# Earlier transfers and an earlier, spread preparation in the last attention unit, and reciprocals nine steps behind a group

## The edit

Four things move. In the last unit the fetches for the passes go from steps 24 to 34 to steps 2 to 10, and the loads of the first block's sums and reciprocals get steps 13 and 15. The first block's preparation goes from steps 28 to 54 to steps 20 to 47. The products with W_o go from steps 38 to 41 to 28 to 31. In every unit the reciprocals of a group's sums, and their store, go from 16 to 9 steps behind the group's last tile. No arithmetic is added or taken away.

```diff
--- before.py
+++ after.py
@@ -109,7 +109,7 @@
             rounds += 1
             self.add("o_copy", c + self.LATE, (g, rounds))
             self.add("ctx_store", c + 5, (g,))
-            self.add("inv_store", c + 16, (g,))
+            self.add("inv_store", c + 9, (g,))
         self.n = len(self.tiles)
         self.rounds = rounds
         self.masked = masked
@@ -658,12 +658,12 @@
         N, G = ST.n, GROUPS
         SENDS = GH
         LAST_GROUP = (UNITS - 1, G - 1)
-        FETCH = 24
 
         APPLY, TURN_LOW, COMPOSE, APPLY_DOWN, TURN_UP = -41, -28, -24, -22, -8
         SUMS = (-32, -22, -15)
         DOWN_STORE, UP_STORE = -24, 2
-        FIRST_TURN = 52
+        FIRST_TURN = 44
+        CONVERT = 27, 29, 34, 36
 
         def units(eng, step):
 
@@ -703,29 +703,32 @@
             for z in range(2):
                 ones_rows(k, sp, z)
 
-            def fetch_for_passes(i):
-                if i == 0:
+            def fetch_for_passes(s):
+
+                if s == 2:
                     sp.wait_ge(values_ready, UNITS)
+                    sp.dma_start(k.wo_raw[:], w.W_o.rearrange("(t p) n -> p t n", p=P)).then_inc(k.wo_loaded, 16)
+                elif s == 3:
+                    sp.dma_start(k.x_all[:, 0], k.x_tiles[0]).then_inc(k.x_zero, 16)
+                elif 4 <= s < 8:
+                    if s == 4:
+                        sp.wait_ge(k.matrix_stored, 16 * 2)
+                    dram, raw = k.pieces[s - 4][:2]
+                    sp.dma_start(raw, dram).then_inc(k.weights_loaded[s - 4], 16)
+                elif 8 <= s < 7 + NBLK:
+                    sp.dma_start(k.x_all[:, s - 7], k.x_tiles[s - 7]).then_inc(k.x_first, 16)
+                elif s == 13:
                     for z in range(2):
                         sp.wait_ge(ctx_stored[z], 16 * ((G // 2) * (UNITS - 1) + (z == 0)))
+                    k.load_sums(sp, 0)
+                elif s == 15:
+                    for z in range(2):
                         sp.wait_ge(inv_stored[z], 16 * ((G // 2) * (UNITS - 1) + (z == 0)))
-                    k.load_sums(sp, 0)
                     k.load_inverse(sp, 0)
-                elif i == 1:
-                    sp.dma_start(k.wo_raw[:], w.W_o.rearrange("(t p) n -> p t n", p=P)).then_inc(k.wo_loaded, 16)
-                elif i == 2:
-                    sp.dma_start(k.x_all[:, 0], k.x_tiles[0]).then_inc(k.x_zero, 16)
-                elif i < 7:
-                    if i == 3:
-                        sp.wait_ge(k.matrix_stored, 16 * 2)
-                    dram, raw = k.pieces[i - 3][:2]
-                    sp.dma_start(raw, dram).then_inc(k.weights_loaded[i - 3], 16)
-                elif i == 7:
+                elif s == 24:
                     sp.wait_ge(ctx_stored[1], 16 * ((G // 2) * (UNITS - 1) + 1))
                     k.load_sums(sp, 1)
-                else:
-                    sp.dma_start(k.x_all[:, i - 7], k.x_tiles[i - 7]).then_inc(k.x_first, 16)
-                if i == 7 + NBLK - 1:
+                elif s == 30:
                     sp.wait_ge(k.scaled, 1)
                     sp.wait_ge(inv_stored[1], 16 * ((G // 2) * (UNITS - 1) + 1))
                     k.load_inverse(sp, 1)
@@ -764,8 +767,8 @@
                     sp.wait_ge(inv_ready, G * v + g + 1)
                     apart(sp)
                     sp.dma_start(k.inv[v, g], inv_sums[:, g % 2]).then_inc(inv_stored[g % 2], 16)
-                if u == UNITS - 1 and FETCH <= s < FETCH + 7 + NBLK:
-                    fetch_for_passes(s - FETCH)
+                if u == UNITS - 1:
+                    fetch_for_passes(s)
                 if u == 0 and s == DOWN_STORE:
                     sp.wait_ge(down_copied, 4)
                     sp.dma_start(k.down_dram, k.down_matrix[:]).then_inc(k.matrix_stored, 16)
@@ -798,11 +801,11 @@
                 return ins
 
             def first_block(s):
-                if s == FETCH + 4:
+                if s == 20:
                     k.normalise(pool, 0)
-                elif s == FETCH + 8:
+                elif s == 22:
                     k.add_bias(pool, 0)
-                elif s == 46:
+                elif s == 39:
                     k.inverse_std(pool, 1, 0)
 
             def step(u, z, s, before, after):
@@ -864,27 +867,27 @@
 
             def first_block(s):
 
-                if s == FETCH + 9:
+                if s == 24:
                     dve.wait_ge(k.wo_loaded, 16)
                     dve.wait_ge(peak_ready, N * UNITS)
                     dve.tensor_copy(k.wo_half[0][:], k.wo_raw[:]).then_inc(k.wo_high, 1)
                     dve.wait_ge(k.wo_high, 1)
                     dve.tensor_tensor(k.wo_half[1][:], k.wo_raw[:], k.wo_half[0][:], ALU.subtract).then_inc(k.wo_low, 1)
-                elif s == FETCH + 10:
+                elif s == 25:
                     dve.wait_ge(k.scaled, 1)
                     dve.tensor_copy(k.first_context[0][:], k.num[:, 0]).then_inc(k.copied_a, 1)
                     dve.wait_ge(k.copied_a, 1)
                     dve.tensor_tensor(k.first_context[1][:], k.num[:, 0], k.first_context[0][:], ALU.subtract)\
                         .then_inc(k.low_a, 1)
-                elif s in (FETCH + 12, FETCH + 14, FETCH + 16, FETCH + 18):
-                    i = (s - FETCH - 12) // 2
+                elif s in CONVERT:
+                    i = CONVERT.index(s)
                     _, raw, high, low = k.pieces[i]
                     dve.wait_ge(k.weights_loaded[i], 16)
                     dve.wait_ge(score_ready, 2 * N * (UNITS - 1))
                     dve.tensor_copy(high, raw).then_inc(k.weights_high, 1)
                     dve.wait_ge(k.weights_high, i + 1)
                     dve.tensor_tensor(low, raw, high, ALU.subtract).then_inc(k.weights_low, 1)
-                elif s == 44:
+                elif s == 32:
                     dve.wait_ge(k.w_ready, 1)
                     dve.wait_ge(k.biased, 1)
                     for a in range(2):
@@ -897,14 +900,14 @@
                     dve.wait_ge(k.stat_step[1], TT)
                     for a in range(TT):
                         dve.bn_aggr(k.mean_var[:, 1, a], k.stats[:, 1, a]).then_inc(k.stats_done[1], 1)
-                elif s == 48:
+                elif s == 41:
                     dve.wait_ge(k.rstd_done[1], 1)
                     dve.wait_ge(k.stats_done[1], TT)
                     for a in range(TT):
                         ins = dve.tensor_scalar(k.first_xn[:, a], k.x_mid_first[:, a], k.mean_var[:, 1, a, 0:1],
                                                 k.rstd[:, 1, a:a + 1], ALU.subtract, ALU.mult)
                     ins.then_inc(k.xn_done[1], 1)
-                elif s == FIRST_TURN + 2:
+                elif s == FIRST_TURN + 3:
                     dve.wait_ge(k.turn_b, 1)
                     for c in range(CT):
                         dve.tensor_copy(k.x_t[0][:, c], p_turn[:, c]).then_inc(k.copied_b, 1)
@@ -1094,8 +1097,8 @@
                     last.then_inc(round_done, 1)
 
             def first_block(s):
-                if 38 <= s < 38 + TT:
-                    a = s - 38
+                if 28 <= s < 28 + TT:
+                    a = s - 28
                     if a == 0:
                         pe.wait_ge(k.wo_low, 1)
                         pe.wait_ge(k.low_a, 1)
```

## The program it belongs to

```python
x = x + attn_a(layernorm(x), W_q, W_k, W_v, W_o, b_o)    # 16 heads of 16, 2048 rows, causal softmax
x = x + ffn(layernorm(x), W_exp, b_exp, up_weights, up_bias, down_weights, W_con, b_con, down_bias)
x = x + attn_b(layernorm(x), time_decay, ..., Wk, Wv, Wr, Wo)
x = x + ffn(layernorm(x), ...)
# attn_a: softmax(q @ k.T / 4, causal) @ v per head, heads joined, then ctx @ W_o + b_o
# x is (4, 2048, 256) in float32; the feed-forward is 256 -> 1024 -> gelu -> 256
```

## The kernel as it stood

| | before |
|---|---|
| median of 3 runs | 732.11 us (728.7 to 748.08) |
| the profiled execution's own time | 723.2 us |
| its span, slowest core | 720.4 us |
| TensorE busy | 647.3 us (90%) |
| VectorE busy | 542.9 us (75%) |
| ScalarE busy | 433.9 us (60%) |
| GpSimd busy | 170.2 us (24%) |
| DMA | 46.76 MB, mean 65 GB/s |

### Its profile

One profiled execution on the slowest core, in us unless ns is written; L12 is line 12 of the kernel. 1 busy time (PEld: TensorE's weight loads), 2 busy tenths in 40 slices (PEclk: granted clock), 3 DMA queues, 4 the chain that ended last, 5 costly groups with the idle time before them and its releaser, 6 DMA issues. The chain is left out here.

```text
span 720.4 us, 13085 instructions; the slowest of 8 cores (712.1 to 720.4 us)
## 1 busy us (share of the span) xinstructions
PE 647.3 (90%) x4964; PEld 380.6 (53%) x4964; DVE 542.9 (75%) x735; ACT 433.9 (60%) x815; POOL 170.2 (24%) x328
## 2 busy tenths in 40 slices
PE   1789798899999999999999999879899799897987
PEld 1677343434434444344444444233588788686957
DVE  4795499988999989999998999291076787766632
ACT  2554148377788877888878888849536151633141
POOL 1450134211202222013121031270632322202020
PEclk9889799999999999999999999979899999998989
DMA  6959811192000840007400000660110000000000
GB/s 192 292 183 202 205 42 59 21 200 48 3 17 3 135 91 4 17 2 123 102 4 19 1 18 32 172 186 25 55 56 24 1 0 1 1 1 0 1 30 29
DMA packets 26214, 46.76 MB, mean 65 GB/s; under 512 B 7272, under 2 KB 13544, under 8 KB 24488
## 3 DMA queue, kind: packets, MB, share of 16 engines
q1 hardware_dynamic: 25288, 42.99, 24.6%
q10 hardware_dynamic: 864, 2.95, 1.3%
HBM read 29.54 MB, written 15.86 MB: 63 GB/s over the span
## 5 line engine op out<-in xcount | busy, mean ns | idle before, releaser
L989 ACT ACTIVATE prob<-p_score 128x512 f32<-128x512 f32 x510 | 277.1, 611 | 74.0 <-PE p_score L1013 65.5
L854 DVE TENSOR_REDUCE part_max<-p_peak 128x2 f32<-128x1024 f32 x224 | 267.5, 1216 | 27.3 <-PE p_peak L1047 25.0
L1047 PE MATMUL p_peak<-k_op,q_op 48*128 48x512 f32 (+3 forms) x640 | 195.6, 424 | 0.0
L1013 PE MATMUL p_score<-q_op,k_op 50*128 50x512 f32 (+3 forms) x601 | 189.4, 408 | 3.6 <-DVE part_max L854 1.5
L1075 PE MATMUL p_out<-prob,v_op 128*32 128x256 f32 (+3 forms) x2008 | 166.7, 410 | 0.9 <-ACT o_t L995 0.4
L1013 PEld LDWEIGHTS p_score<-q_op,k_op 50*128 50x128 f32 x601 | 87.6, 186 | 97.0 <-DVE part_max L854 49.9
L796 POOL TENSOR_SCALAR_AFFINE_SELECT prob<-prob 128x256 f32<-128x256 f32 (+1 forms) x112 | 52.0, 481 | 193.0 <-ACT prob L989 193.0
L1047 PEld LDWEIGHTS p_peak<-k_op,q_op 48*128 48x128 f32 x640 | 88.0, 187 | 14.2 <-issue 13.8
L1075 PEld LDWEIGHTS p_out<-prob,v_op 128*32 128x32 f32 x2008 | 41.3, 108 | 75.2 <-issue 39.3
L1758 PE MATMUL d_h<-x_t,up_half 128*128 128x512 f32 x288 | 74.4, 418 | 4.8 <-PEq L612 2.7
L1771 PE MATMUL d_y<-down_half,d_hidden 128*128 128x256 f32 x576 | 75.3, 292 | 3.6 <-DVE d_hidden L1497 3.6
(11 more groups left out here) (169 smaller groups left out, 677.1 us busy)
## 6 DMA issues: line engine op xcount, KB each, us to landing
q_op<-q_parts SPq DMA_DIRECT2D x18, 256.0 KB, 8.6
k_op<-k_parts SPq DMA_DIRECT2D x18, 256.0 KB, 8.6
q_parts<-a_parts SPq DMA_DIRECT2D x8, 512.0 KB, 6.4
k_parts<-a_parts SPq DMA_DIRECT2D x8, 512.0 KB, 10.0
ctx<-o_t SPq DMA_DIRECT2D x16, 256.0 KB, 2.0
x_early<-in_x SPq DMA_DIRECT2D x4, 512.0 KB, 7.8
num<-ctx SPq DMA_DIRECT2D x16, 128.0 KB
inv_rows<-inv SPq DMA_DIRECT2D x16, 128.0 KB
```

What stands on the lines that cost most here:

```text
L854: dve.tensor_reduce(part_max[:, g, 2 * p:2 * p + 2, at], tile, AX.X, ALU.max)\
L989: act.activation(prob[:, i % ST.PBUF, par, :], bank_of(u, z, s, par), ACT.Exp, scale=SCALE)\
L1013: return pe.matmul(out[:, at:at + n], k_op[z][half(par, ROWS), p, kb * P:(kb + 1) * P], q_op[z][half(par, ROWS), p, q0:q0 + n], start=True ...
L1047: return pe.matmul(bank[:, at:at + n], q_op[y][half(par, PROD), p, q0:q0 + P], k_op[y][half(par, PROD), p, key:key + n], start=start, stop ...
```

## Timing with the edit

Change in run time: +3.4%.

| | before | after |
|---|---|---|
| median | 732.11 us (728.7 to 748.08) | 748.14 us (741.91 to 771.81) |
| ratio to before | | 1.0335, 95% interval 1.0249 to 1.0421 |
| the profiled execution's own time | 723.2 us | 747.76 us |
| its span, slowest core | 720.4 us (core 6) | 746.0 us (core 5) |
| spans of all cores | 712.1 to 720.4 us | 730.5 to 746.0 us |

The kernel became 3.35% slower: 748.1 us, just above the predicted range of 717 to 748. Medians and ranges take in every execution, while the ratios leave out each kernel's slower ones, in which some cores ran longer at a lower granted clock.

What follows compares the result with a forecast made beforehand. ScalarE's exponentials were taken to bound the last unit's last 44 steps, and VectorE's back-to-back maxima the early part of each unit. -8 + 10 us gave about 734 us; the forecast was 733 us, range 717 to 748.

Steps and rivals of the forecast that it cites:

- What the early reciprocals wait for: Early in each unit, amid operand loads: VectorE stands about 2.5 us for the sums at groups 0 and 3, about seven waits.
- its own two times: Early in a unit: VectorE reaches the reciprocal at about 338.7 us; the sums should land near 341.5 us.
- What a wait costs: Early in each unit: 1.5 us lost on each of about seven waits after the buffered maxima, 10 us in all.
- the strongest way to slower: At each early wait TensorE idles until its clock falls: some 4 us each, 28 in all, 752 us; slower by over 2%: 0.17.
- What the last unit gives back: Last 44 steps of the last unit: earlier transfers remove TensorE's wait for the split context, gaining 8 of 10 us.
- The queue: In the operand-load stretch: a context store needs 7.9 us to land, and the small sums transfer lands behind it in the same queue.
- The sum: Whole kernel: -8 us in the last unit plus 10 us of early waits, about 734 us, no change; within 2%: 0.68.
- the prediction's last case: Early in each unit: sums land before they are wanted, only the last unit's gain stays, 722 us; faster by over 2%: 0.15.

## Afterwards

### Why the prediction was wrong

The main cause of the slowdown is the reciprocals at 9 steps behind a group instead of 16. VectorE comes to them before the sums have landed, holds up the row maxima, TensorE stands, and its clock falls to the lower level. With only this line changed the kernel took 752.4 us, 3.04% above the kernel before (2.22 to 3.87%); with only the reciprocals of units 0 to 2 put back, the changed kernel took 734.4 us, beside 732.9 for the kernel before, and from the first context store to the last one of unit 2 its cores took the 270.4 us of before (mean of the 8), the changed kernel's 291.9. In that stretch the granted clock was 1.00 on every core of the kernel before and of the one with these reciprocals put back, and 0.945 in the mean of the changed kernel's cores.

- **What the early reciprocals wait for: right.** The prediction read that they would meet the stretch in which the next unit's operands are loaded, where a store took 7.9 us to land, and that groups 0 and 3 of each unit would wait, about seven times and about 2.5 us each (its own two times, 338.7 and 341.5 us, make 2.8). In the profile after, a core waits 5.3 times ahead of the last 44 steps, 2.0 us each, 10.4 us in all (mean of the 8 cores); the groups between, which meet no loads, never wait. With the reciprocals at 12 steps the waits were 0.3 us a core and the ratio was 0.998 (0.989 to 1.006).
- **What a wait costs: the step that failed.** The prediction took 1.5 us for each wait, since a buffered maximum absorbs part of it, 10 us in all, and put the fall of TensorE's clock behind a wait at nothing in its sum. Early in units 0 to 2, up to the last context store of unit 2, a core waited 4.5 times, 9.6 us in all, and lost 21.4 us: 4.8 us a wait, about three times the term. The wait is only the first part. On core 5 of the changed kernel, after a wait of 3.42 us in which TensorE was busy 1.99 of 5 us, the granted clock was 0.50 for the next 10 us; the maxima, 1.23 us apart at the full clock, came 2.2 to 2.5 us apart. From this group's store to the next took 24.1 us where it takes 17.0 before: 7.1 us for a wait of 3.4. Over the cores TensorE ran at the lower level for 32.4 us in these stretches, before for none. At 2.2 to 2.5 us a step instead of 1.3 (17.0 us for 13 steps) the fall of the clock cost 13 to 15 us, as an estimate: about 3 us a wait, which leaves 1.4 to 1.8 for the rest. So by this estimate 1.5 us was near for the wait itself, and the clock was the term left out. The prediction had named this as the strongest way to slower, at 4 us a wait, 28 in all and 752 us, and had read such a fall in the last unit of the trace before; but it gave it 0.17 and left it out of the sum. The Trainium skill ("TensorE: Matmul & The Clock Gate", section "HAM oscillation — how this bites in real kernels") tells of the same pattern, matmuls that start at the half clock each time behind a wait for a transfer; the 0.50 behind these waits agrees.
- **The length of a wait does not tell whether the clock falls.** Behind a wait of 1.16 us at unit 0's last group on core 5 it stayed at 1.00. Behind waits of 1.39 and 1.48 us at the same place on cores 7 and 0 it was 0.50 for 23.9 us, longer than behind any wait of 2 to 4 us (13.7 at most), and from the next store to the one behind it took 26.0 us where it takes 17.1 and 17.0 before. Core 7, the wait and the windows around it (columns: us; busy us of PE, PEld, DVE, ACT and POOL; granted clock, DMA share, GB/s):

```profile
250.92 0.25 DVE L941 RECIPROCAL inv_sums<-sums 128x16 f32<-128x16 f32 x1 [1.39 <-DMA sums<-o_t]
```

```profile
250.00:255.00 5.00, 3.84 (x26) 1.54 (x26) 3.68 (x4) 2.65 (x6) 0.00 (x0) 0.72 0.98 189
255.00:260.00 5.00, 5.00 (x32) 1.46 (x32) 2.61 (x3) 2.55 (x5) 0.41 (x1) 0.50 0.98 204
...
270.00:275.00 5.00, 5.00 (x28) 1.72 (x30) 2.48 (x3) 2.17 (x4) 0.00 (x0) 0.50 0.00 0
```

- **What the last unit gives back: right in kind, half in size.** The prediction counted 8 us of 10. The last unit took 82.3 us instead of 86.3, a gain of 4.0; with the reciprocals of units 0 to 2 put back 82.7. The transfers did start earlier, but the rows of reciprocals landed 11.3 us after they were asked for, 485.6 against 474.3 us on core 5. Their request moved 9 steps ahead (24 to 15) and the product that hangs on them 10 (38 to 28), so there was no more room between the two than before. TensorE still stood 3.3 us there for the split context (7.05 on core 6 before), and its clock fell to 0.54 again. About half the stall was taken away, and on seven of the eight cores a fall behind it came all the same, for 3.4 to 6.8 us instead of 10.2.
- **The queue: open in part.** The prediction said that the sums are late since they stand behind the loads in the same queue. With the sums asked for from ScalarE's queue instead, their last packet ended 5.5 us after the request behind a unit's last group, as from SyncE's queue (5.4), so there it is the DMA engines full of loads that fit, in whichever queue. Behind the first groups of units 1 and 2 it ended after 3.9 us instead of 6.3, in a run that was slower in everything, so a part of the order of the queue is not excluded.
- **The sum.** -4.0 in the last unit and +21.4 behind the units' ends make 17.4 us of the 20.6 by which the last context store came later. The other 3.2 are a fall of the clock on two of the eight cores at 125 to 150 us, ahead of everything that the change moves. Whether the kernel before has as many of these in its other executions stays open; they make the slowest core's time scatter, but the six other cores of the changed kernel, 730.5 to 736.0 us against 712.1 to 720.4 before, show the loss without them. (In the prediction's last case, the gain alone, 8 us from 732 makes 724 and not 722.)

### What to carry to other kernels

Where an engine that feeds TensorE runs without slack, price a wait placed into its stream by the wait and by the clock that TensorE loses behind it; here 9.6 us of waits a core cost 21.4 us. To take a step earlier, read from the trace how long its input takes to land in that stretch, under that load, and come later than that: 12 steps (7.5 to 9.6 us after the request) left waits of at most 0.7 us and cost nothing that was measured, 9 steps cost 3%. And give one stage's early deadline to that stage alone: only the last unit had a use for early reciprocals, yet the three other units paid for them.

### What was not expected of the hardware

- TensorE's clock can fall behind a far shorter stand than the 3 to 4 us of the longest waits. With the sums asked for by ScalarE, TensorE stood 0.90 us, was busy 3.98 of 5 us, and its granted clock was then 0.50 for about 20 us. In the changed kernel, on core 7, it was busy 3.84 of 5 us around a wait of 1.39 and the clock was at 0.50 for 23.9 us; on core 5 it was busy 3.96 of 5 us around a wait of 1.16 and the clock stayed at 1.00. What tells these apart wasn't settled.
- A small transfer among loads is not quick: the reciprocals at 9 steps that waited for the spread of the sums, 8 KB, began 5.4 to 8.5 us after the request to SyncE's queue. In the last steps of the changed kernel, where no operand loads run, such a wait ended 1.9 us after the request.
- Moving one request from SyncE to ScalarE took the kernel with the reciprocals at 9 steps from 752.4 to 777.2 us, although it removed nearly all the waits that it was meant to remove.
